# Attention prologue ahead of four stacked recurrences: halved first load, condition value outside the attention, compact transposes placed by GpSimd, and a new order on every engine

## The edit

The first chunk's load and the load of the Q and K weights are cut in two, the loads are issued in another order, and the first projections run by half chunks. The condition's value no longer enters V: as the rows of each softmax add up to one, (1 - alpha) times it is added to `x` by GpSimd, and VectorE adds the attention to that sum. The splitting, the three DMAs and the product that added it go. For chunks 0 to 2 VectorE transposes the whole chunk in one instruction into a compact tile, and GpSimd copies its four blocks to their places; chunk 3 is transposed as before. The largest sum reaches all partitions by one product. The instructions stand in a new order on all engines. The loop over the steps is unchanged.

```diff
         def _(sp):
             x_v = xT_in.rearrange("d b t -> d (b t)")
-            sp.dma_start(xT[:, 0:CT], x_v[:, 0:CT]).then_inc(ld_x[0], 16)
-            sp.dma_start(small[:, :], small_in).then_inc(ld_small, 16)
-            sp.dma_start(wv[:, :, :], wv_in).then_inc(ld_wv, 16)
-            sp.dma_start(xT[:, CT:2 * CT], x_v[:, CT:2 * CT]).then_inc(ld_x[1], 16)
-            sp.dma_start(WH[:, :, :], wh_in).then_inc(ld_wh, 16)
-            for c in (2, 3):
+            for half in range(2):
+                cols = slice(half * CT // 2, (half + 1) * CT // 2)
+                sp.dma_start(xT[:, cols], x_v[:, cols]).then_inc(ld_x0[half], 16)
+            def chunk(c):
                 cols = slice(c * CT, (c + 1) * CT)
                 sp.dma_start(xT[:, cols], x_v[:, cols]).then_inc(ld_x[c], 16)
+
+            chunk(1)
+            sp.dma_start(small[:, :], small_in).then_inc(ld_small, 16)
             sp.dma_start(gb_in[:, :, :], gate_bias_in).then_inc(ld_gb, 16)
-
-            sp.wait_ge(v1_split, 1)
-            for part in range(3):
-                sp.dma_start(v1_rows[part * GB:(part + 1) * GB, :, :], v1_parts[:, part, :]).then_inc(v1_moved, 16)
+            sp.dma_start(wv[:, :, :], wv_in).then_inc(ld_wv, 16)
+            chunk(2)
+            chunk(3)
+            sp.dma_start(WH[:, :, :], wh_in).then_inc(ld_wh, 16)
             sp.dma_start(WX[:, :, :], wx_in).then_inc(ld_wx, 16)
...
+            def with_condition(c):
+                cols, batch = slice(c * CT, (c + 1) * CT), slice(c * CB, (c + 1) * CB)
+                for loaded in ld_x0 if c == 0 else ld_x[c:c + 1]:
+                    pool.wait_ge(loaded, 16)
+                nc.gpsimd.tensor_tensor(x_and_v1[:, cols].rearrange("p (b t) -> p b t", t=S),
+                                        xT[:, cols].rearrange("p (b t) -> p b t", t=S),
+                                        v1T[:, batch].unsqueeze(2).to_broadcast([D, CB, S]),
+                                        ALU.add).then_inc(with_v1, 1)
+
+            def placed(c):
+                g = slice(c * CG, (c + 1) * CG)
+                pool.wait_ge(close_ready, c + 1)
+                for j in range(GB):
+                    q = slice(j * S, (j + 1) * S)
+                    nc.gpsimd.tensor_copy(probT[q, g, q], probT_close[q, g, :]).then_inc(pT_placed, 1)
+                    pool.wait_ge(pT_placed, c * GB + j + 1)
...
+            pool.wait_ge(ld_gb, 16)
+            nc.gpsimd.tensor_copy(gate_bias[:, :, :], gb_in[:, :, :]).then_inc(gb_chain, 1)
+            bias_rest(0)
+            bias_rest(1)
+            pool.wait_ge(gb_chain, 5)
+            pool.wait_ge(v1_ready, 1)
+            with_condition(0)
+            with_condition(1)
+            pool.wait_ge(p1_ready, 1)
+            with_condition(2)
+            pool.wait_ge(with_v1, 3)
+            pool.wait_ge(probT_zero, 1)
+            placed(0)
+            with_condition(3)
+            pool.wait_ge(with_v1, NC)
+            placed(1)
+            placed(2)
...
-            act.dma_start(wqk[:, :, :], wqk_in).then_inc(ld_qk, 16)
+            for which in range(2):
+                act.dma_start(wqk[:, which, :], wqk_in[:, which, :]).then_inc(ld_qk[which], 16)
...
             act.wait_ge(ld_small, 16)
             q_out(0)
             k_out(0)
-            act.wait_ge(ld_wh, 16)
-            nc.scalar.activation(WXs[:, :, :], WH[:, :, :], ACT.Abs, accum_out=abs_sum[:, :]).then_inc(abs_ready, 1)
             q_out(1)
             k_out(1)
             exp_of(0)
             q_out(2)
+            exp_of(1)
             k_out(2)
             act.wait_ge(d1_ready, 1)
             nc.scalar.activation(e1[:, :], d1[:, :], ACT.Exp, scale=SCALE).then_inc(e1_ready, 1)
-            exp_of(1)
+            act.wait_ge(ld_wh, 16)
+            nc.scalar.activation(WXs[:, :, :], WH[:, :, :], ACT.Abs, accum_out=abs_sum[:, :]).then_inc(abs_ready, 1)
             q_out(3)
+            v_out(0)
             k_out(3)
-            v_out(0)
             exp_of(2)
-            act.wait_ge(scale_ready, 1)
+            v_out(1)
+            exp_of(3)
+            act.wait_ge(up_ready, 1)
             scaled_cols()
-            exp_of(3)
-            v_out(1)
-            scaled(WHhi, WH, 0, whi_ready)
             act.wait_ge(ld_wx, 16)
             scaled(WXs, WX, 0, wxs_ready)
             v_out(2)
-
+            v_out(3)
+            scaled(WHhi, WH, 0, whi_ready)
             act.wait_ge(table_loaded, 1)
             nc.scalar.activation(table_probe[:, :], warm[:, 0:1], ACT.Sigmoid).then_inc(table_loaded, 1)
-            v_out(3)
             scaled(WHhi, WH, 1, whi_ready)
             scaled(WXs, WX, 1, wxs_ready)
             unscale = act.alloc_register("unscale")
+            act.wait_ge(scale_ready, 1)
             act.reg_load(unscale, down[0:1, 0:1])
...
+            def transposed_close(c):
+                g = slice(c * CG, (c + 1) * CG)
+                dve.wait_ge(sm_prob, c + 1)
+                nc.vector.transpose(probT_close[:, g, :], prob[:, g, :]).then_inc(close_ready, 1)
+
             def residual(c, steps, done):
                 if steps.start == 0:
                     dve.wait_ge(o_ps, c + 1)
+                    dve.wait_ge(with_v1, c + 1)
                 nc.vector.tensor_tensor(x_run[:, steps, c * CB:(c + 1) * CB].rearrange("p t b -> p b t"),
                                         bank[B_O[c]][:, :].rearrange("p (b t) -> p b t", t=S)[:, :, steps],
-                                        xT[:, c * CT:(c + 1) * CT].rearrange("p (b t) -> p b t", t=S)[:, :, steps],
+                                        x_and_v1[:, c * CT:(c + 1) * CT].rearrange("p (b t) -> p b t", t=S)[:, :, steps],
                                         ALU.add).then_inc(done, 1)
...
+            def condition_value():
+                dve.wait_ge(side_mm, 1)
+                dve.wait_ge(rest_ready, 1)
+                nc.vector.tensor_scalar(v1T[:, :], bank[B_SIDE][:, SIDE_V:SIDE_V + B], BV, rest_of_alpha[:, :], ALU.add,
+                                        ALU.mult).then_inc(v1_ready, 1)
+
+            def condition_q():
+                nc.vector.tensor_scalar(q1T[:, :], bank[B_SIDE][:, SIDE_Q:SIDE_Q + B], BQ1, None,
+                                        ALU.add).then_inc(qk1_ready, 1)
+
+            def condition_k():
+                nc.vector.tensor_scalar(k1T[:, :], bank[B_SIDE][:, SIDE_K:SIDE_K + B], BK1, None,
+                                        ALU.add).then_inc(qk1_ready, 1)
+
+            def condition_qk():
+                dve.wait_ge(qk1_ready, 2)
+                nc.vector.tensor_tensor(qk1[:, :], q1T[:, :], k1T[:, :], ALU.mult).then_inc(qk1_ready, 1)
...
             dve.wait_ge(ld_small, 16)
-            nc.vector.tensor_scalar(q1T[:, :], bank[B_SIDE][:, SIDE_Q:SIDE_Q + B], BQ1, None,
-                                    ALU.add).then_inc(qk1_ready, 1)
-            nc.vector.tensor_scalar(k1T[:, :], bank[B_SIDE][:, SIDE_K:SIDE_K + B], BK1, None,
-                                    ALU.add).then_inc(qk1_ready, 1)
-            dve.wait_ge(qk1_ready, 2)
-            nc.vector.tensor_tensor(qk1[:, :], q1T[:, :], k1T[:, :], ALU.mult).then_inc(qk1_ready, 1)
+            nc.vector.tensor_scalar(rest_of_alpha[:, :], ALPHA, -1.0, 1.0, ALU.mult, ALU.add).then_inc(rest_ready, 1)
+            condition_value()
             row_max(0)
+            condition_q()
             less_max(0)
-            dve.wait_ge(s1_ps, 1)
-            nc.vector.tensor_copy(s1[:, :], bank[B_SIDE][:, SIDE_S:SIDE_S + NG]).then_inc(s1_ready, 1)
+            condition_k()
+            row_max(1)
+            row_sum(0)
+            less_max(1)
+            condition_qk()
+            reciprocal(0)
+            over_sum(0)
+            row_sum(1)
+            first_scores_out()
+            reciprocal(1)
+            first_softmax_less_max()
+            over_sum(1)
+            first_softmax_sum()
+            first_softmax_reciprocal()
+            first_softmax_end()
+            less_first(0)
+            row_max(2)
+            transposed_close(0)
+            less_max(2)
             largest_abs_sum()
-            first_softmax_less_max()
-            row_sum(0)
-            reciprocal(0)
-            row_max(1)
-            over_sum(0)
-            less_max(1)
+            less_first(1)
             scale_step(0)
-            first_softmax_sum()
+            transposed_close(1)
             scale_step(1)
-            first_softmax_reciprocal()
+            row_sum(2)
             scale_step(2)
-            first_softmax_end()
-            scale_step(3)
-            less_first(0)
-            scale_step(5)
-            row_sum(1)
+            row_max(3)
+            reciprocal(2)
+            less_max(3)
+            scale_up()
+            over_sum(2)
+            scale_down()
+            row_sum(3)
+            less_first(2)
+            reciprocal(3)
             scaled_condition()
-            transposed(0, range(GB))
-            row_max(2)
```

(174 more changed lines are left out.)

16 lines of the change are left out of this document (removed).

## What the kernel has to compute

```python
def attention(X1, X2, ...):
    X1e = jnp.broadcast_to(X1[:, None, :], (B, S, Dm))
    X = jnp.concatenate([X1e, X2], axis=-1)
    Q1 = X1e @ Wq1 + bq1
    K1 = X1e @ Wk1 + bk1
    Q2 = X2 @ Wq2 + bq2
    K2 = X2 @ Wk2 + bk2
    V = X @ Wv + bv
    s = 1.0 / jnp.sqrt(jnp.float32(Dm))
    A1 = jnp.einsum('bqd,bkd->bqk', Q1, K1) * s
    A2 = jnp.einsum('bqd,bkd->bqk', Q2, K2) * s
    A = jax.nn.softmax(A2, axis=-1) - alpha * jax.nn.softmax(A1, axis=-1)
    return jnp.einsum('bqk,bkd->bqd', A, V)

x = x + attention(cond, x, ...)
x = x + lstm_1(x, cond, ...)
x = x + rnn_2(x, cond, ...)
x = x + lstm_3(x, cond, ...)
```

## The kernel as it stood

| quantity | value |
|---|---|
| time, median of 3 (lowest to highest) | 116.73 us (116.62 to 116.99) |
| profiled execution | 116.7 us |
| its span in the profile | 114.9 us |
| TensorE busy over the span | 103.7 us (90%) |
| TensorE idle between 5.78 us and 28.39 us | none shown |
| first gate of LSTM 1 on ScalarE | 28.41 us |

### Its profile

How to read it: one execution, slowest core, us unless ns; L and a number is a source line. 1 busy time by engine, 2 the same in 40 slices (tenths; PEclk the granted TensorE clock), 3 DMA queues, 4 the chain that set the end, 5 groups by cost and what they waited for, 6 DMA issues and landing times.

```text
span 114.9 us, 3970 instructions
## 1 busy us (share of the span) xinstructions
PE 103.7 (90%) x1470; PEld 85.9 (75%) x1470; DVE 87.7 (76%) x452; ACT 69.5 (61%) x347; POOL 24.8 (22%) x53
## 2 busy tenths in 40 slices
PE   6599999999798999999999999999999999896840
PEld 2144557889687989889898898988989889784610
DVE  0006599996888989889898898988989889895541
ACT  5048657892344866668666686666866668674430
POOL 7843800000011030330303303033030330303110
PEclk9999999999999999999999999999999999999996
DMA  2892510000000000001001010010010000000000
GB/s 59 267 394 91 153 71 3 0 0 6 0 0 6 3 23 6 23 0 31 23 0 29 3 29 23 0 31 0 23 27 1 23 9 26 23 6 23 0 23 23
DMA packets 3935, 4.24 MB, mean 37 GB/s; under 512 B 621, under 2 KB 3021, under 8 KB 3917
## 3 DMA queue, kind: packets, MB, share of 16 engines
q1 hardware_dynamic: 3772, 3.87, 10.6%
q10 hardware_dynamic: 144, 0.13, 0.4%
HBM read 2.90 MB, written 1.05 MB: 34 GB/s over the span
## 4 chain that ended last, share of the span: by engine, by line
DVE 47%; PE 32%; ACT 9%; issue 5%; DMA 4%
DVE ig_fc L580 13%; DVE bank L586 11%; PE bank L672 7%; DVE hlo L619 6%; DVE h L600 5%; PE bank L770 5%; DVE hhi L592 5%; DMA wqk<-wqk_in 4%; ACT gates L322 4%; PE bank L755 4%; PE bank L712 4%; PE bank L684 3%; DVE x_run L612 3%; DVE h2lo L606 3%; PE bank L764 2%
## 5 line engine op out<-in xcount | busy, mean ns | idle before, releaser
L755 PE MATMUL bank<-x_run,WXs 128*128 128x128 f32 x256 | 38.2, 285 | 0.6 <-DVE x_run L612 0.6
L755 PEld LDWEIGHTS bank<-x_run,WXs 128*128 128x128 f32 x256 | 32.3, 192 | 1.4 <-DVE x_run L612 1.0
L322 ACT ACTIVATE gates<-bank 128x128 f32<-128x128 f32 x64 | 17.8, 278 | 14.5 <-PE bank L770 11.9
L580 DVE TENSOR_TENSOR ig_fc<-gates,bank 128x128 f32<-128x128 f32 x64 | 18.3, 285 | 8.0 <-ACT bank L331 7.4
L764 PE MATMUL bank<-hhi,WHhi 128*128 128x64 f16 x248 | 23.0, 193 | 1.2 <-DVE hhi L592 1.1
L764 PE MATMUL bank<-hhi,WHlo 128*128 128x64 f16 x248 | 22.7, 193 | 0.0
L347 ACT ACTIVATE bank<-bank 128x64 f32<-128x64 f32 x64 | 13.3, 208 | 11.7 <-DVE bank L586 9.5
L764 PEld LDWEIGHTS bank<-hhi,WHhi 128*128 128x128 f16 x248 | 17.7, 97 | 2.9 <-DVE hhi L592 2.2
L229 POOL TENSOR_TENSOR x_run<-x_run,h 128x128 f32<-128x128 f32 x15 | 7.4, 492 | 56.3 <-DVE h L600 56.3
L770 PE MATMUL bank<-hlo,WHhi 128*128 128x64 f16 x248 | 17.8, 195 | 1.6
L764 PEld LDWEIGHTS bank<-hhi,WHlo 128*128 128x128 f16 x248 | 16.9, 98 | 0.4
(11 more groups left out here) (106 smaller groups left out, 159.5 us busy)
## 6 DMA issues: line engine op xcount, KB each, us to landing
xT<-xT_in SPq DMA_DIRECT2D x4, 256.0 KB, 5.7
out<-x_run SPq DMA_DIRECT2D x16, 64.0 KB, 1.6
WH<-wh_in SPq DMA_DIRECT2D x1, 576.0 KB, 6.0
WX<-wx_in SPq DMA_DIRECT2D x1, 576.0 KB, 4.5
wv<-wv_in SPq DMA_DIRECT2D x1, 256.0 KB, 4.9
gb_in<-gate_bias_in SPq DMA_DIRECT2D x1, 144.0 KB, 6.5
small<-small_in SPq DMA_DIRECT2D x1, 130.5 KB, 4.7
wqk<-wqk_in ACTq DMA_DIRECT2D x1, 128.0 KB, 4.9
```

What stands on the lines that cost most here:

```text
L322: nc.scalar.activation(L.gates[:, 0:2, :], pair_cols(L.banks[(t // 2) % 2], 0, 2, t % 2), ACT.Sigmoid, scale=unscale).then_inc(L.if_r, 1)
L580: nc.vector.tensor_tensor(L.igfc[:, :, :], L.gates[:, 0:2, :], L.g_and_c, ALU.mult).then_inc(L.igfc_r, 1)
L755: last = mm(bank[L.banks[p % 2]][:, g * PB:(g + 1) * PB], WXs[:, L.w0 + g, :], x_of(p), start=False, stop=False, skip_group_check=True)
```

## Expected

TensorE was taken to bound the kernel up to LSTM 1's first gate, with the loop unchanged. 1.95 us of removed work plus 0.8 us of start gave 2.75 us: 116.73 - 2.75 + 0.3 (stalls) is about 114.3 us, range 113.4 to 115.6 us.

## On the chip

The edit saved 2.8% of the run time.

The kernel after took 113.62 us (median of 6, 112.87 to 114.11), the kernel before beside it 116.83 us (median of 6). The ratio is 0.9717, 95% interval 0.9683 to 0.9752: 3.2 us faster. The forecast was 114.3 us with 113.4 to 115.6 us as its range.

The account below looks back on a forecast made before the run.

Parts of the forecast that it names:

- TensorE bounds the kernel up to the first gate: Prologue up to LSTM 1's first gate: waits run through TensorE's products from 5.65 to 28.4 us, so savings reach the end.
- relief that keeps it out of the way: VectorE in the prologue: sixteen transposes of 301 ns become three large and four small, so it should not hold up TensorE.
- the sum: Prologue saving: 1.95 us of TensorE work plus 0.8 us of earlier start, 2.75 us in all.
- TensorE's removed work: Prologue chain: four value products at 0.32 us, a bias product 0.36 us, the largest-sum product 0.31 us; 1.95 us saved.
- the single product for the largest sum: TensorE in the prologue: the product that spread the largest sum goes, saving 0.31 us.
- The start: Before the first product: TensorE idled 1.3 us for weights; with half the bytes 0.8 us of it comes back.
- Stalls: Prologue: 0.3 us taken off for late GpSimd copies and ScalarE being ready only about the first gates.
- GpSimd's lead over the attention of chunk 2: GpSimd's last copies should end about 1 us before the attention of chunk 2 wants them.
- The strongest way to end slower: GpSimd needs 2 us per sum and 2 us per chunk's copies; attention waits some 3 us, time about 117.3 us.

## Looking back

### Why the prediction was right, and where its steps were not

**Main cause.** The kernel before had two engines at the limit of the prologue: TensorE without a gap from 5.78 us to the first gate, and VectorE, which finished the sum that TensorE needs at 27.10 us, 0.15 us before TensorE came for it, about the 0.14 us that the hand-over itself takes where TensorE waits for it. The change relieves both. Taking the four value products out of the kernel before, and nothing else (the condition's value is then missing from the result), left 116.44 us against 116.71 us (ratio 1.0008, 0.9987 to 1.0029). Taking them out and replacing twelve small transposes by three large ones, with GpSimd's copies, gave 114.4 us against 116.56 us (ratio 0.9795): 2.2 us, most of the gain. The other way round, the new kernel with the small transposes put back kept 0.65 us of its 3.2 us (116.06 us against 116.71 us). With four products of the same size put back, on zero operands, it took 115.62 us; at the higher granted clock that most executions of the new kernel had, 114.77 us against its 113.53 us. With the products in place the rest of the change, VectorE's relief and the halved start included, still brought 1.1 us or more. So taking out the products pays, in the kernel before, only with VectorE's relief. That VectorE's relief alone would not have paid in the kernel before was not run; it is argued from TensorE's line without a gap.

**The second part is the start.** With the first chunk and its weights loaded whole, the new kernel took 114.28 us against 116.56 us (ratio 0.9793, where the full change has 0.9717): 0.9 us by the ratios, and 0.3 us if only the executions at the higher granted clock are compared. In the old kernel the same halving brought nothing (116.9 us against 116.71 us). 2.05% from the pair of edits and 0.76% from the halving make 2.81%, and the whole change measures 2.83%. That sum says no more than that the new kernel with whole loads (0.9793) and the old kernel with the pair of edits (0.9795) are equally long, each with an interval of 0.3 to 0.5% to either side. What the new order and the condition's value outside the attention bring, or cost, was not run by itself; together it is small, at most some 0.7 us either way by those intervals.

**"TensorE bounds the kernel up to the first gate": only half true.** This is the step that failed. The chain of waits names one engine, and I took its savings as savings of the whole. The step that would have shown the second bound is one look further: when does the other input of the last product come? VectorE's work was named in the prediction as relief that keeps it out of the way, but it was given no time, and by the sum a version without it would have gained as much. It gained 0.65 us. That the sum held for the whole change is in part luck: the change also relieved the engine that the sum did not price.

**TensorE's removed work: forecast 1.95 us, found 2.35 us, or 1.80 us less the new waits.** The forecast counted the four value products, a product that added a bias and a product that spread the largest sum. From the first product to the first gate's input TensorE took 28.39 - 5.78 = 22.61 us before and 25.35 - 4.54 = 20.81 us after. The parts are these, each from the distances of starts in the two timelines:

| part of TensorE's work | before | after | saved |
|---|---|---|---|
| V, value and attention products | 9.29 us | 7.58 us | 1.71 us |
| products of the condition | 1.22 us | 0.78 us | 0.44 us |
| its scores and the largest sum | 0.74 us | 0.51 us | 0.23 us |
| projections, scores, bias and first products | 11.36 us | 11.39 us | -0.03 us |
| new waits (0.21 and 0.34 us) | 0 | 0.55 us | -0.55 us |

The four products took 1.23 us of the first line; the other 0.48 us is that V and attention products now follow each other with less between them. The old timeline has TensorE's weight load idle for 0.23 us behind each of the four bf16 products of 512 columns, the new one shows no such gap between V and attention products. The prediction left that out and overstated what the single product for the largest sum saves.

**The start: forecast 0.8 us, found 1.24 us in the trace** (first product at 4.54 instead of 5.78 us) and 0.3 to 0.9 us in the time of the new kernel with whole loads. In this trace it no longer waits for data; its first weights follow the warm-up products.

**Stalls: forecast 0.3 us, found 0.55 us, from another cause.** I had expected ScalarE or GpSimd's copies to be late. The waits were for the sums of absolute weights (0.21 us, ScalarE) and for their maximum (0.34 us, VectorE). On VectorE's way to that maximum two instructions took 1.55 us longer than elsewhere, both beside GpSimd's sums of `x` and the condition's value. In the timeline of the kernel after:

```profile
10.23 2.05 POOL L204 TENSOR_TENSOR x_and_v<-xT,v1T 128x512 f32<-128x512 f32 x2
...
11.48 0.95 DVE L443 TENSOR_TENSOR sc_d<-sc_e,sc_m 128x128 f32<-128x128 f32 x1
...
14.01 1.05 POOL L204 TENSOR_TENSOR x_and_v<-xT,v1T 128x512 f32<-128x512 f32 x1 [1.73 <-DVE p L492]
14.04 1.17 DVE L452 TENSOR_TENSOR prob<-sc_d,p 128x128 f32<-128x128 f32 x1
...
19.99 1.33 POOL L214 COPY probT<-probT_close 32x128 f32<-32x128 f32 x4 [0.20 <-DVE probT_close L467]
...
21.43 2.01 PE L754 MATMUL bank<-probT,v_tok 128*128 128x128 f32 x16
```

Two VectorE instructions that take 0.28 and 0.29 us elsewhere took 0.95 and 1.17 us and ended 0.15 us behind a sum of GpSimd (10.23 + 2.05 = 12.28 us and 14.01 + 1.05 = 15.06 us). Without GpSimd's sums, in the old kernel with both edits, the same two groups averaged 281 and 289 ns. The Trainium skill says this of the chip in "SBUF — State Buffer", section "Who interferes with whom": VectorE with two inputs in SBUF and a GpSimd instruction that reads SBUF exclude each other, and the second to start is blocked until the first has ended. This trace agrees beside the sums; the instructions between them with one input in SBUF kept their time, a sum by rows (L433) with 0.29 us at 10.48 us among them. Beside GpSimd's copies, which are 0.3 us long each, VectorE instructions of these two kinds kept 0.24 to 0.32 us. What a kernel without these sums would gain in time was not run.

**GpSimd's lead over the attention of chunk 2: forecast 1 us, found 0.1 us.** A sum took 1.05 us (1.2 forecast) and four copies 1.33 to 1.49 us (1.2 forecast). But the copies of chunk 2 could start only at 19.99 us, when VectorE had transposed it, and ended at 21.32 us, 0.11 us before the products that read them. The strongest way to end slower that the prediction named, placed blocks that come too late, did not come in, but by a hair.

**The total** came out near the forecast, 113.62 us against 114.3 us, because the removed work and the relief of VectorE arrived together. Its terms were each off: 0.4 us more removed work than forecast, 0.4 us more at the start and 0.25 us more waiting make, with the last against the other two, the 0.6 us by which the first gate came earlier than the sum had it.

### What to carry to other kernels

- An engine without gaps in the chain of waits may have another one right behind it. Before a saving on the first is counted, read from the timeline when the last input from every other engine is ready; here that was 0.15 us, and a saving of 1.2 us on TensorE alone bought nothing.
- When a single edit measures as useless, try it together with the relief of the engine that the chain changes over to. Undoing the edits one at a time from the finished kernel shows each at full price: here 1.2 us for the products (at equal granted clock) and 2.6 us for the transposes, more together than the 3.2 us that there are.
- Before the medians of two kernels are compared, look at the granted clock of their executions. With the products put back, five of nine had 0.976 to 0.979 and were 1.1 us longer than the other four.
- Work moved to GpSimd is not free for VectorE: by this trace it belongs beside VectorE instructions that read PSUM or only one tile of SBUF. Such a placement was not tried here.

### What the hardware showed that was not expected

- VectorE transposes 128 by 128 fp32 elements in 32x32 blocks in 301 ns, as long as 32 by 128 (301 ns). Four times the partitions cost nothing here. The Trainium skill, "VectorE: DVE Perf Modes", section "The three transpose paths", has 311 ns for VectorE at 128x128 in bf16 and says that it gives sixteen transposed blocks and not one transposed square. The 301 ns in fp32 lie close to its figure, and this kernel has to place the blocks afterwards.
- A 12-row bf16 product of 512 columns between fp32 products costs 0.41 us and not the 0.32 us of its own chain entry: TensorE's weight load sits idle for 0.23 us behind it.
- The first pair of projections took 1.96 us in the kernel before, 1.89 us in the kernel after, and 2.24, 2.49, 2.56 and 2.63 us in four of the other kernels, two of which had the same code there as one that took 1.95 or 1.89 us. The granted clock reads 1.00 (2.4 GHz) in all these stretches. In all four the nine warm-up products ahead had taken 4.02 us, against 3.47 us in the kernel before and 3.71 us in the kernel after. But with the four products put back they also took 4.02 us, and the first pair 1.95 us, so that is not all of it. The durations point to a lower clock than the one that is read: the warm-up products' weight loads start 0.43 us apart, so 512 columns pass at about 1.2 per ns, the pace of the lower of the clock's two levels (1.2 GHz). In two of the four (with whole first loads) TensorE's weight load idled 0.52 us between two of the first products, where it idles 0.24 us in the kernel before:

```profile
6.45 0.31 PEld L689 LDWEIGHTS bank<-xT,wqk 128*128 128x128 f32 x1 [0.52 <-issue]
...
6.28 0.19 PEld L672 LDWEIGHTS bank<-xT,wqk 128*128 128x128 f32 x1 [0.24 <-issue]
```

The first line is from the old kernel with both edits, the second from the kernel before. That some of the first products still ran at the lower level is the likeliest reading, but nothing was run to test it. The spread blurs the comparison of single executions by some 0.6 us, which is why the sizes above rest on the timed executions where they can.
